# Mixture-of-experts block on one core: more warm-up matmuls, group-wise row waits computed on GpSimd, all shared-expert projections moved behind the slot loop, and read-back loads issued by two engines

### Which function is being tuned?

```python
def xattn(h, token_ids, W):                 # W = ctx_2048, used as Wg, Wu and Wd
    expert_ids = minimum(clip(token_ids, 0, 12499) // 3125, 3)
    for e in range(4):
        g, u = silu(h @ W[e].T), h @ W[e].T
        out = where(expert_ids == e, (g * u) @ W[e], out)

def ffn(h, router_weight, e_bias, w_up, w_down, shared_up, shared_down):
    scores = sigmoid(h @ router_weight.T)
    idx = topk2_within_two_best_groups(scores + e_bias)
    w = scores[idx] / (scores[idx].sum(-1) + 1e-20)
    routed = sum over the 2 chosen e of w_e * (relu(h @ w_up[e])**2 @ w_down[e])
    return routed + relu(h @ shared_up)**2 @ shared_down

x = x + xattn(layernorm(x), token_ids, ctx_2048)
x = x + ffn(layernorm(x), ...)
```

### What does the change do?

- The first run of warm-up matmuls (results unused) grows from 12 to 17, and 5 more follow the first pair's up-projection.
- GpSimd, no longer VectorE, computes how many slots must be done before stores go out, from a copy of the expert starts that VectorE makes in `place_rows`. It does so ahead of the gathers, for 7 groups of row tiles in place of 15 single tiles, and waits once per group. VectorE's `steps_of_tiles` goes.
- All 8 shared down-projections stand behind the slot loop. VectorE adds tiles 0 to 3 before the first output tile, and 4 to 7 within output tiles 1 to 4.
- VectorE reads all 31 slot experts into registers ahead of the loop; TensorE reads 4 ahead of it and 27 behind the first up-projection.
- The read-back loads of odd tiles are issued by ScalarE.

```diff
-SD_EARLY, EARLY_PAIRS = 2, 6
+ROW_GROUPS = [3, 7, 9, 11, 12, 13, 14]
+SD_EARLY = 0
-WARM_UP = 12
+WARM_UP, KEEP_WARM = 17, 5
...
             sp.wait_ge(y_out, 16 * NR)
-            for t in range(NT):
+            for t in range(0, NT, 2):
                 sp.dma_start(back[:, t, :], routed_t[:, t, :]).then_inc(back_in[t], 16)
...
+            for g, r in enumerate(ROW_GROUPS):
+                pool.memset(group_end[:, g:g + 1], float(P * (r + 1) - 1)).then_inc(steps_chain, 1)
+                pool.memset(last_step[:, g:g + 1], float(Y_SLOTS + r + E2)).then_inc(steps_chain, 1)
+            pool.memset(begun_later[:], 0.0).then_inc(steps_chain, 1)
+            k = 2 * len(ROW_GROUPS) + 1
+            pool.wait_ge(steps_chain, k)
+            pool.wait_ge(start2_saved, 1)
+            pool.tensor_tensor(begun_later[:, :, 0:E2 - 1],
+                               start2[:].unsqueeze(1).broadcast_to([P, len(ROW_GROUPS), E2 - 1]),
+                               group_end[:].unsqueeze(2).broadcast_to([P, len(ROW_GROUPS), E2 - 1]),
+                               ALU.subtract).then_inc(steps_chain, 1)
+            pool.wait_ge(steps_chain, k + 1)
+            pool.tensor_scalar(begun_later[:], begun_later[:], 0.0, 1.0, ALU.max, ALU.min).then_inc(steps_chain, 1)
+            pool.wait_ge(steps_chain, k + 2)
+            half = E2 // 2
+            while half:
+                pool.tensor_tensor(begun_later[:, :, 0:half], begun_later[:, :, 0:half],
+                                   begun_later[:, :, half:2 * half], ALU.add).then_inc(steps_chain, 1)
+                half //= 2
+                k += 1
+                pool.wait_ge(steps_chain, k + 2)
+            pool.tensor_tensor(last_step[:], last_step[:], begun_later[:, :, 0], ALU.subtract).then_inc(steps_chain, 1)
+            pool.wait_ge(steps_chain, k + 3)
+            pool.tensor_copy(steps_reg[:], last_step[:]).then_inc(steps_chain, 1)
+            pool.wait_ge(steps_chain, k + 4)
+            steps = [pool.value_load(steps_reg[0:1, g:g + 1], min_val=Y_SLOTS + r + 1, max_val=Y_SLOTS + r + E2)
+                     for g, r in enumerate(ROW_GROUPS)]
+
             pool.wait_ge(table_out, 16 * NT)
             pool.wait_ge(rows_ready, 1)
...
-            pool.wait_ge(steps_ready, 1)
-            steps = [pool.value_load(steps_reg[0:1, r:r + 1], min_val=Y_SLOTS + r + 1, max_val=Y_SLOTS + r + E2)
-                     for r in range(NR - 1)]
+            waited = 0
             for r in range(NR):
                 if r < NR - 1:
-                    pool.wait_ge(y_free, steps[r])
-                    pool.sem_inc(row_tile_done, 1)
-                    pool.wait_ge(row_tile_done, r + 1)
+                    if r == 0 or r - 1 in ROW_GROUPS:
+                        waited += 1
+                        pool.wait_ge(y_free, steps[waited - 1])
+                        pool.sem_inc(row_group_done, 1)
+                        pool.wait_ge(row_group_done, waited)
...
-            warm_up()
+            warm_up(WARM_UP)
...
             hidden(0, e[0])
+            warm_up(KEEP_WARM)
...
-            shared_down_tile(0)
             pe.wait_ge(wd_in, 16)
             pe.wait_ge(pairs2_ready, 1)
-            e = pair_experts(mybir.EngineType.PE, e_reg2, 0, NP2, NR - 1, E2 - 1)
+            e = pair_experts(mybir.EngineType.PE, e_reg2, 0, 4, NR - 1, E2 - 1)
             transpose_slots(0)
             transpose_slots(1)
             for n in range(NP2 + 1):
                 if n < NP2:
                     slot_up(n, e[n])
                 if n == 0:
-                    shared_down_tile(1)
+                    e += pair_experts(mybir.EngineType.PE, e_reg2, 4, NP2, NR - 1, E2 - 1)
...
+            act.wait_ge(y_out, 16 * NR)
+            for t in range(1, NT, 2):
+                act.dma_start(back[:, t, :], routed_t[:, t, :]).then_inc(back_in[t], 16)
...
             def place_rows():
                 dve.wait_ge(ranked, 1)
-                link(V.tensor_tensor(cand[:], hit[:], RANKS...
+                then(V.tensor_tensor(cand[:], hit[:], RANKS...
+                dve.wait_ge(started2, 1)
+                V.tensor_copy(start2[:], START2).then_inc(start2_saved, 1)
+                settle()
...
-            e = pair_experts(mybir.EngineType.DVE, e_reg2, 0, EARLY_PAIRS, NR - 1, E2 - 1)
+            e = pair_experts(mybir.EngineType.DVE, e_reg2, 0, NP2, NR - 1, E2 - 1)
...
                 add_rows(n, e[n])
-                if n < SD_EARLY:
-                    add_shared(n)
-                if n == SD_EARLY:
-                    steps_of_tiles()
-                if n % 5 == 0 and len(e) < NP2:
-                    e += pair_experts(mybir.EngineType.DVE, e_reg2, len(e), min(len(e) + 5, NP2), NR - 1, E2 - 1)
                 if n == NR:
                     weigh()
-            for t in range(SD_EARLY, 5):
+            for t in range(4):
                 add_shared(t)
             settle()
             for t in range(NT):
                 xt = X[:, t * D:(t + 1) * D]
-                if t in (2, 4, 6):
-                    add_shared(t // 2 + 4)
-                dve.wait_ge(shared_added, max(t + 1, SD_EARLY))
+                if t >= 1 and t + 3 < NT:
+                    add_shared(t + 3)
+                dve.wait_ge(shared_added, t + 1)
                 dve.wait_ge(back_in[t], 16)
```

More of the change, by code:

```diff
@@ L155, in build @@
         mask2 = sb("mask2", [P, NP2])
-        later = sb("later", [P, NR - 1])
-        row_steps = sb("row_steps", [P, NR - 1])
-        steps_reg = sb("steps_reg", [P, NR - 1], I32)
+        start2 = sb("start2", [P, E2 - 1])
+        group_end = sb("group_end", [P, len(ROW_GROUPS)])
+        last_step = sb("last_step", [P, len(ROW_GROUPS)])
+        begun_later = sb("begun_later", [P, len(ROW_GROUPS), E2])
+        steps_reg = sb("steps_reg", [P, len(ROW_GROUPS)], I32)
         def bank(name):
@@ L207, in build @@
         pairs2_ready = sem("pairs2_ready")
-        steps_ready, row_tile_done = sem("steps_ready"), sem("row_tile_done")
+        start2_saved, steps_chain, row_group_done = sem("start2_saved"), sem("steps_chain"), sem("row_group_done")
         gs_ready = sem("gs_ready")
@@ L400, in transpose_w, with warm_up @@
                 last.then_inc(w_moved, 1)
-            def warm_up():
-                for i in range(WARM_UP):
+            def warm_up(n):
+                for i in range(n):
                     pe.matmul(COUNT[:], ones[:], at_lane1[:, 0:CT, :].rearrange("p j n -> p (j n)"),
@@ L802, in pair_masks @@
                 dve.sem_inc(ready, 1)
[L804 to L808, removed]
             def norm_stats(t):
@@ L939, in place_rows @@
                 dve.wait_ge(ranked, 1)
-                link(V.tensor_tensor(cand[:], hit[:], RANKS.rearrange("p (t e) -> p t e", e=E2).unsqueeze(1)
+                then(V.tensor_tensor(cand[:], hit[:], RANKS.rearrange("p (t e) -> p t e", e=E2).unsqueeze(1)
                                      .broadcast_to([P, K2, NT, E2]), ALU.mult))
+                dve.wait_ge(started2, 1)
+                V.tensor_copy(start2[:], START2).then_inc(start2_saved, 1)
+                settle()
                 with nc.allow_low_precision(reason="one whole number and zeros"):
```

### What did one profiled run look like?

How to read it: one execution, slowest core, us unless ns; L and a number is a source line. 1 busy time by engine, 2 the same in 40 slices (tenths; PEclk the granted TensorE clock), 3 DMA queues, 4 the chain that set the end, 5 groups by cost and what they waited for, 6 DMA issues and landing times.

```text
span 131.1 us, 2520 instructions
## 1 busy us (share of the span) xinstructions
PE 102.6 (78%) x591; PEld 79.9 (61%) x591; DVE 84.9 (65%) x299; ACT 47.9 (37%) x117; POOL 61.2 (47%) x85
## 2 busy tenths in 40 slices
PE   0496569899999999898959999998497999983000
PEld 0482459688899784354538887986385878861000
DVE  2856876977767688988901875774865772399500
ACT  4079252665533337735632545543021220000000
POOL 7257830000992400000777777357878632038750
PEclk9999855999999999999999999999999999999555
DMA  2816989132399995000186666646555321597230
GB/s 46 283 25 188 324 278 354 69 129 80 129 270 316 375 396 205 0 0 5 43 267 209 206 202 179 219 168 215 192 189 208 124 80 40 178 325 265 80 120 0
DMA packets 13902, 22.88 MB, mean 174 GB/s; under 512 B 2096, under 2 KB 8640, under 8 KB 13888
## 3 DMA queue, kind: packets, MB, share of 16 engines
q1 hardware_dynamic: 10528, 12.22, 27.4%
q0 software_dynamic: 3360, 10.49, 24.7%
HBM read 11.56 MB, written 4.19 MB: 120 GB/s over the span
## 4 chain that ended last, share of the span: by engine, by line
PE 40%; DVE 22%; issue 11%; DMA 10%; POOL 6%; DVEq 4%; ACT 2%; POOLq 1%; SPq 0%
PE Y L556 9%; PE H L548 7%; PE Y L465 5%; PE T L417 5%; PE H L454 4%; PE H L481 3%; DMA ctx_raw<-in_ctx 3%; DMA X<-in_x,token_of 3%; DVEq L229 3%; DVE Y L975 3%; PE M L511 3%; PE M L475 2%; POOL out L372 2%; DMA XS<-routed 2%; DMA routed<-Y,dest 2%
## 5 line engine op out<-in xcount | busy, mean ns | idle before, releaser
L353 POOL DMA_INDIRECT XS<-table,source x16 | 16.1, 1008 | 20.8 <-DVE source L961 16.2
L556 PE MATMUL Y<-WD,AT 128*128 (+1 forms) x62 | 19.8, 402 | 4.1 <-DVE AT L968 4.0
L367 POOL DMA_INDIRECT routed<-Y,dest x16 | 16.0, 1001 | 11.2 <-DVE Y L975 6.9
L548 PE MATMUL H<-XST,W 128*128 (+1 forms) x124 | 19.2, 277 | 0.3 <-issue 0.3
L548 PEld LDWEIGHTS H<-XST,W 128*128 128x128 f32 x124 | 16.7, 191 | 2.6 <-issue 1.4
L975 DVE SCALAR_TENSOR_TENSOR Y<-Y,mask 128x256 f32 (+1 forms) x31 | 15.0, 484 | 5.0 <-PE Y L556 2.4
L968 DVE TENSOR_TENSOR AT<-R 128x128 f32<-128x128 f32 x31 | 9.0, 290 | 11.6 <-ACT R L683 10.0
L341 POOL TENSOR_SCALAR XN<-X,mv 128x256 f32<-128x256 f32 x7 | 6.6, 947 | 18.7 <-DVE mv L860 18.6
L511 PE MATMUL M<-sd,GS 128*128 128x256 f32 x64 | 14.5, 380 | 0.5 <-DVE X L886 0.5
L481 PE MATMUL H<-XT,su 128*128 128x512 f32 x32 | 14.6, 600 | 0.0
L683 ACT ACTIVATE R<-H 128x128 f32<-128x128 f32 x31 | 8.6, 278 | 16.3 <-PE H L548 14.7
(11 more groups left out here) (156 smaller groups left out, 149.6 us busy)
## 6 DMA issues: line engine op xcount, KB each, us to landing
W<-WU SPq DMA_DIRECT2D x31, 128.0 KB
W<-WT SPq DMA_DIRECT2D x11, 256.0 KB, 4.0
WU<-in_L_ffn_w_up POOLq DMA_DIRECT2D x1, 2048.0 KB, 12.4
WD<-in_L_ffn_w_down POOLq DMA_DIRECT2D x1, 2048.0 KB, 15.1
XS<-routed SPq DMA_DIRECT2D x8, 256.0 KB, 4.1
ctx_raw<-in_ctx SPq DMA_DIRECT2D x2, 512.0 KB, 4.2
table<-XN SPq DMA_DIRECT2D x8, 128.0 KB, 7.5
su<-in_L_ffn_shared_up SPq DMA_DIRECT2D x1, 512.0 KB, 5.6
```

What stands on the lines that cost most here:

```text
L353: pool.indirect_dma_start(XS[:, r, :], None, table, bass.IndirectOffsetOnAxis(ap=source[:, r:r + 1], axis=0), bounds_check=TOKENS - 1, oob ...
L367: pool.indirect_dma_start(routed, bass.IndirectOffsetOnAxis(ap=dest[:, r:r + 1], axis=0), Y[:, r * D:(r + 1) * D], None, bounds_check=ROWS ...
L548: last = pe.matmul(H[use % 2][:, 0:P], W2[:, n % NW2, kb * F2:(kb + 1) * F2], XST[:, bass.ds(n * D - e * D + kb * P, P)], start=(kb == 0), ...
L556: pe.matmul(YB[use % 2][:, 0:D], AT[:, n % 2, :], WD[:, bass.ds(e * D, D)], start=True, stop=True).then_inc(y_ready, 1)
```

### How fast was the old version?

| | before |
|---|---|
| time, median of 3 runs | 134.11 us (133.94 to 134.26) |
| the profiled execution's own time | 132.85 us |
| its span | 131.1 us |
| mean granted TensorE clock | 0.937 |
| TensorE matmuls, busy | 102.6 us (78%) |
| VectorE, busy | 84.9 us (65%) |
| GpSimd, busy | 61.2 us (47%) |
| ScalarE, busy | 47.9 us (37%) |
| shared down-projection (L511), 64 matmuls for 8 tiles | 14.5 us |
| GpSimd idle before the gathers (L353), ended by VectorE's `source` | 16.2 us |

### Faster or slower?

Change in run time: +2.1%.

The changed kernel is slower. It took 136.60 us (median of 4 runs, 135.66 to 137.30) against 134.03 us (median of 4 runs, 132.68 to 134.26); the ratio is 1.021, with a 95% interval of 1.011 to 1.030, so it is slower beyond the noise, and whether by more than 2% stays open. Its profiled execution took 135.66 us, over a span of 133.9 us (before: 131.1 us).

The account below looks back on a forecast made before the run. Three stages set the end: first-layer gate, gathers and slots from 62 us, then store, read-back and eight scatters. Terms summed to about -3.2 us, GpSimd's chain added about +0.3: total -2.9, so 131.2 us, range 129.7 to 133.0.

Parts of the forecast that it names:

- GpSimd's new chain: Ahead of the gathers: GpSimd's new small operations may end just after the indices are ready, about +0.3 us.
- Two shared tiles fewer ahead of the slots: Slot stage: frees 3.6 us of TensorE's queue, but slots then meet the gathers, last landing near 85.3 us: -1.2 us.
- The tail: Last store to last scatter: shared tiles four to seven come every 1.8 us, scatters want one each 1.3: +1.1 us.
- VectorE's register loads taken out of the loop: Slot loop: removes stops of 1.35 and 1.07 us; reading all 31 beforehand falls into VectorE's wait: -2.4 us.
- The first layer: Before the gathers: warm-up ends the clock drop, norm steps let only 0.9 us through (-0.9); copying starts costs +0.25 us.
- The copy of the starts: Ahead of the gather indices: copying the expert starts first costs +0.25 us.
- Loads from two engines: Read-back behind the last store: two issuing engines change little, as the first load sets the start: -0.1 us.
- The forecast's own way to a slower time: Gathers delayed 2 us by GpSimd's chain, clock drops anyway, outputs 2 us later than counted: about 135.0 us; slower 0.09.
- a drop of the clock in the first layer: TensorE around 18 us, clock 0.50: extra warm-up expected to remove the drop; the slower case has it happen anyway.

### Why was the prediction wrong?

The forecast was 131.2 us, 2.9 us faster; the time is 136.6 us, 2.6 us slower. The main cause is twofold. GpSimd's seven register loads stand ahead of the gathers and hold them up by 3.7 us, which uses up all that the first layer (1.5 us) and the slots (2.0 us) gained by the last store. And two shared-expert tiles were moved from a stretch in which TensorE waits for rows anyway to the tail, which is 2.3 us longer from the last store to the last scatter. With the loads moved behind the gathers the changed kernel took 132.9 us, with the shared tiles put back 134.0 us, with both 130.3 us, against 133.0 us for the kernel before in the same group.

- **GpSimd's new chain, forecast +0.3 us, measured +3.7 us.** This is the step that failed most: the forecast priced the chain by its small operations and gave the seven register loads behind them, ahead of the gathers, no term. The arithmetic did end in time (59.65 us, against 60.06 for the indices); the loads took 4.07 us, 0.58 each. The forecast knew such loads only as a gap of 3.29 us between the last gather and the first store of the kernel before, which it took for their whole price. That gap held only the end of 15 loads. As one group in that kernel's trace (durations in ns, first and last start):

```profile
L358 POOLq TENSOR_LOAD <-steps_reg x15: 282/292/627, 76.3 to 84.9; - x15
```

They are 0.6 us apart too, but most run while GpSimd is busy with gathers already issued (the last starts at 82.12 us). Put behind the gathers, seven loads left no gap (0.30 us from the last gather to the first store). The same instructions cost nothing behind a queue of gathers and their full length ahead of it.

- **Two shared tiles fewer ahead of the slots, forecast -1.2 us, measured -0.1 us.** The forecast let the last gather land 3 us behind its start. In the changed kernel the last gathered tile is transposed 4.36 us behind that start (84.41 to 88.77), 4.35 with the shared tiles put back, and 4.45 with both the loads and the tiles moved back; in the kernel before it was 4.53. So the slots were already within 0.2 us of the pace of the gathers, and TensorE's 3.5 us had nowhere to go. With the tiles put back the last store started at 109.50 us in place of 109.52.
- **The tail, forecast +1.1 us, measured +2.3 us.** The mechanism was right and the size was not; by the forecast's own figures four tiles, each 0.5 us late, already make 2.0. TensorE's 64 matmuls take 13.83 us, 1.73 per tile. The first scatter comes 7.87 us behind the last store in place of 7.11, and the next four are 1.7 us apart instead of 1.3. Putting the tiles back took 1.87 us of the 2.34 away. The other 0.47 us is as large as what two issuing engines cost (last point).
- **VectorE's register loads taken out of the loop, forecast -2.4 us, measured -2.0 us.** Right as far as the traces show: last transposition to last store went from 22.74 to 20.75 us, and the stops of 1.35 and 1.07 us are gone from the chain of waits. No run has this edit alone.
- **The first layer, forecast -0.9 and +0.25 us, measured -1.50 us in all.** `source`, the row indices of the gathers, comes 1.50 us earlier. VectorE's norm steps let more through than counted, since they too began earlier: the gate at 23.02 us moved by 1.75. The copy of the starts itself adds nothing visible (0.46 us between the operations around it in both kernels); the stretch behind it is 0.22 us longer because VectorE's operations took longer there (four of 128x512 took 2.66 us in place of 2.49) while GpSimd's new chain ran; no run tests that link. The longer warm-up alone, put into the kernel before, moved the first gather by 1.6 us and the time by about 1 (132.0 us against 133.0).
- **Loads from two engines, forecast -0.1 us.** The sign was wrong where the loads set the start. With the shared tiles in their old places the first product comes 5.2 to 5.3 us behind the last store with one issuing engine (three traces) and 5.75 and 5.79 with two, and the last scatter 16.3 and 16.4 us in place of 16.8; the times themselves can't tell the two forms apart. In the changed kernel the fourth shared tile, not the load, sets the first product. The Trainium skill says in "DMA: Bandwidth & Descriptors", section "Issuing engines are not separate DMA queues", that such DMAs run on the same 16 engines and only the issuing time is saved. This agrees: eight loads took 3.65 us to issue from one engine and 1.8 from two, and no rows came sooner.

The forecast's own way to a slower time (135.0 us) named late gathers and later outputs, the two right mechanisms, beside a drop of the clock in the first layer, which did not come (1.00 at 18 us); it gave a slower time 9 chances in 100. In the second layer, where the forecast had no term for it, TensorE's clock did fall to 0.50 from about 66 to 74 us. No run isolates what that cost in the changed kernel: a filler of 18 matmuls only moved the fall to 71 to nearly 78 us, with the time unchanged (136.8 us). But the last gathered tile was transposed as close behind its gather as in the kernel whose clock stayed at 1.00 (4.36 against 4.45 us), so as far as the traces show nothing of the fall was left at that point. With the gathers early and the shared tiles still behind the loop something was left: TensorE paused 0.75 and 1.98 us for rows and 2.41 for its own 27 register loads, the clock fell from 67 to 73 us, and the last transposition came 5.64 us behind its gather.

### What carries over to other kernels?

A register load on an engine that feeds a stage is work in that engine's order: put it behind the instructions that start the stage, where it runs beside transfers already issued, and don't price it by the idle gap that it happens to leave there. Before work is taken out of a stage, ask what paces that stage: if gathers do, the work is free where it stands, and dear behind the last store. And lay two versions side by side by stretches: here both kernels were level at the last store, which hid a delay of 3.7 us and gains of 3.6 us from the total.

### What did the runs show of the hardware?

- A load of a value from on-chip memory into a GpSimd register took 0.28 to 0.51 us in the kernel after (up to 0.90 beside running gathers), and 0.58 us with the two instructions behind it. VectorE's 31 loads took 3.24 to 3.60 us as a group, 0.10 to 0.12 each, and TensorE's 27 took 2.35 to 3.46 us. Part of the latter runs beside matmuls already issued: TensorE's pause was 1.10 us in the kernel after, 0.86 with both edits, 2.41 with late loads alone.
- The time of GpSimd's small operations hardly follows their size here: the clamp of 128x112 took 0.59 us and the subtraction of 128x7 still 0.52, though a cast of 128x7 took 0.19.
- Indirect gathers of 128 rows start 1.30 us apart, and the last of 16 was used 4.35 to 4.58 us behind its start in five of the eight traces, where the slots kept up.
- TensorE's clock fell within one pause of 4.82 us, and, with that pause filled, behind pauses of 0.88 and 1.34 us and within one of 2.08, with little work between.
